# A changed order of VectorE's work and of the first weight loads in the first norm, an early activation, and a feed-forward bias loaded in four quarters

## What was changed

The function table is loaded by a small activation before the first norm. In the first norm VectorE copies the transposes and evicts the value projection ahead of the later tile's statistics, and two tiles' statistics go around the query eviction of every fourth turn. `wv` is issued after the second tile has landed, `wq` and `wk` after the fifth. In stage c each quarter of the bias has its own semaphore: the first quarter is issued behind the first residual chunk, the other three behind the fourth chunk.

```diff
--- before.py
+++ after.py
@@ -195,7 +195,7 @@
              "rcp", "zn", "zx0", "zx1", "zx2", "ones", "bn", "st", "lnv", "rs", "neg", "nmr", "ap",
              "tp_mm", "tp_cp",
              "xq0", "xq1", "xt0", "xt1", "xs0", "xs1", "xr0", "xr1", "xr2", "xr3",
-             "mt0", "mt1", "xa_mm", "gate", "gexp", "wx", "wt_mm", "wt_cp", "cst", "cstb", "lag", "fbx", "fbz", "fba",
+             "mt0", "mt1", "xa_mm", "gate", "gexp", "wx", "wt_mm", "wt_cp", "cst", "cstb", "lag", "fbx0", "fbx1", "fbx2", "fbx3", "fbz", "fba", "warm",
              "xl0", "xl1", "xl2", "xl3", "xc0", "xc1", "xc2", "xc3", "x2s0", "x2s1",
              "wob", "wfb", "wv", "wq", "wk", "bt",
              "wol0", "wol1", "wol2", "wol3", "wfl0", "wfl1", "wfl2", "wfl3",
@@ -379,9 +379,6 @@
             i, og = c_unit(c)
             if c == 0:
                 e.wait_ge(S["pp_mm"], unit_b(s, NB))
-                for q in range(4):
-                    e.dma_start(B["fbx"][:, q * 512:(q + 1) * 512],
-                                D_["fb"].ap()[:, q * 512:(q + 1) * 512]).then_inc(S["fbx"], 16)
             if c == 32:
                 e.wait_ge(S["pp_mm"], unit_c(s, 16))
                 e.dma_start(B["fbz"][:, :], D_["fb"].ap()).then_inc(S["fbz"], 16)
@@ -392,6 +389,9 @@
             e.wait_ge(S[f"x2s{i % 2}"], 16 * (8 * s + i // 2 + 1))
             e.dma_start(c_chunk(B, c), D_["x2"].ap()[s][i][:, og * 512:(og + 1) * 512]
                         ).then_inc(S[f"cc{c % 8}"], 16)
+            for q in {0: (0,), 3: (1, 2, 3)}.get(c, ()):
+                e.dma_start(B["fbx"][:, q * 512:(q + 1) * 512],
+                            D_["fb"].ap()[:, q * 512:(q + 1) * 512]).then_inc(S[f"fbx{q}"], 16)
             if c == 3:
                 second_transpose(s, 14)
                 second_transpose(s, 15)
@@ -419,7 +419,7 @@
 def load_first_weights(e, B, D_, S, early=False):
     e.dma_start(B["wv"][:, :], D_["wv"].ap()[0].rearrange("p c o -> p (c o)")).then_inc(S["wv"], 16)
     if early:
-        e.wait_ge(S["xl2"], 16)
+        e.wait_ge(S["xl0"], 32)
     for w in ("wq", "wk"):
         e.dma_start(B[w][:, :], D_[w].ap()[0].rearrange("p c o -> p (c o)")).then_inc(S[w], 16)
 
@@ -429,8 +429,8 @@
     i, og = c_unit(c)
     fb = B["fbx" if c < 48 else "fbz"]
     e.wait_ge(S[f"cc{c % 8}"], 16 * (8 * s + c // 8 + 1))
-    if c == 0:
-        e.wait_ge(S["fbx"], 64 * (s + 1))
+    if c < 16 and c % 4 == 0:
+        e.wait_ge(S[f"fbx{og}"], 16 * (s + 1))
     if c == 48:
         e.wait_ge(S["fbz"], 16 * (s + 1))
     e.tensor_tensor(c_chunk(B, c), c_chunk(B, c), fb[:, og * 512:(og + 1) * 512],
@@ -448,7 +448,7 @@
     e.dma_start(B["idb"][:, :], D_["idf"].ap()).then_inc(S["cstb"], 16)
     for k in range(2):
         e.memset(ones_columns(B, k), 1.0).then_inc(S["ones"], 1)
-    e.wait_ge(S["xl0"], 16)
+    e.wait_ge(S["xl1"], 16)
     load_first_weights(e, B, D_, S, early=True)
     e.wait_ge(S["ap"], 16)
     e.dma_start(B["lag"][:, :], D_["lag"].ap()).then_inc(S["lag"], 16)
@@ -596,6 +596,9 @@
 
 def scalar_program(e, B, D_, S):
     e.wait_ge(S["cst"], 32)
+
+    e.activation(B["gt"][:, 176:177], B["cst"][:, CST_EPS:CST_EPS + 1], AF.Exp).then_inc(S["warm"], 1)
+    e.wait_ge(S["warm"], 1)
     for i in range(NT):
         if i >= 4:
             e.wait_ge(S["tp_mm"], 4 * (i - 3))
@@ -789,15 +792,22 @@
     first_stats(1)
     n = 0
     for i in range(NT + 1):
-        if i + 2 < NT:
-            first_stats(i + 2)
         for g in range(4 if i < NT else 0):
             e.wait_ge(S["tp_mm"], 4 * i + g + 1)
             e.tensor_copy(B["xnT"][:, i * D + g * 512:i * D + (g + 1) * 512],
                           B["ptp"][g][:, 0:512]).then_inc(S["tp_cp"], 1)
-        for _ in range((3 if i % 4 == 0 else 1) if i else 0):
+        if i:
             evict(e, 0, -1, n, B, S)
             n += 1
+
+        if (i < 4 or i % 4 != 1) and i + 2 < NT:
+            first_stats(i + 2)
+        if i and i % 4 == 0:
+            evict(e, 0, -1, n, B, S)
+            if i + 3 < NT:
+                first_stats(i + 3)
+            evict(e, 0, -1, n + 1, B, S)
+            n += 2
     for s in range(NSEQ):
         if s:
             for n in range(len(GROUPS[-1])):
```

## The program it belongs to

```python
# x: (16, 2048, 2048) float32; 16 heads of 128
def layer(x):
    x = x + attention(layernorm(x))
    return x + ffn(layernorm(x))

def attention(x):            # causal, with an ALiBi slope for each head
    q, k, v = x @ Wq.T, x @ Wk.T, x @ Wv.T
    s = clip(q @ k.T / sqrt(128), -1024, 1024) + slope[h] * j + causal
    return (softmax(s) @ v) @ Wo.T

def ffn(x):                  # a linear layer with bias, and 8 LoRA experts of rank 16, top 2
    base = x @ W.T + b
    top, idx = top_k(x @ gate_w.T + gate_b, 2)
    return base + sum over idx of softmax(top) * ((x @ A[e].T) @ B[e])
```

## The kernel as it stood

| what | value |
|---|---|
| time, median of 3 runs | 2853.25 us (2847.69 to 2857.54) |
| the profiled execution | 2864.74 us, span of its slowest core 2863.2 us |
| spans of the eight cores | 2837.0 to 2863.2 us |
| TensorE (PE) busy | 2729.3 us, 95% |
| VectorE (DVE) busy | 1535.5 us, 54% |
| ScalarE (ACT) busy | 1030.0 us, 36% |
| GpSimd (POOL) busy | 418.1 us, 15% |
| PE in the chain that ended last | 85% |
| mean granted TensorE clock, by core | 0.986 to 0.990 |

### One profiled run, no edit

One profiled execution on the slowest core, in us unless ns is written; L12 is line 12 of the kernel. 1 busy time (PEld: TensorE's weight loads), 2 busy tenths in 40 slices (PEclk: granted clock), 3 DMA queues, 4 the chain that ended last, 5 costly groups with the idle time before them and its releaser, 6 DMA issues.

```text
span 2863.2 us, 56926 instructions; the slowest of 8 cores (2837.0 to 2863.2 us)
## 1 busy us (share of the span) xinstructions
PE 2729.3 (95%) x17752; PEld 1588.9 (55%) x18020; DVE 1535.5 (54%) x3560; ACT 1030.0 (36%) x2129; POOL 418.1 (15%) x844
## 2 busy tenths in 40 slices
PE   5899999999999899989999999999999988998999
PEld 4556666666664444434456666666666544444444
DVE  6566677766666644421124556666666664443211
ACT  4366665544444412200003554444444452121000
POOL 0011110111112100043311111001110120002332
PEclk9999999999999999999999999999999999999999
DMA  8446666655656487687632222222221257877653
GB/s 228 94 100 123 128 129 134 108 82 72 98 77 133 112 206 204 162 230 217 174 106 51 44 43 39 40 40 40 42 38 25 40 153 132 212 202 199 173 155 123
DMA packets 266528, 336.82 MB, mean 118 GB/s; under 512 B 180480, under 2 KB 180608, under 8 KB 255744
## 3 DMA queue, kind: packets, MB, share of 16 engines
q1 hardware_dynamic: 214976, 155.35, 24.9%
q0 software_dynamic: 28224, 110.70, 20.6%
q10 hardware_dynamic: 23040, 67.12, 6.3%
HBM read 284.41 MB, written 92.27 MB: 132 GB/s over the span
## 4 chain that ended last, share of the span: by engine, by line
PE 85%; DVE 5%; DMA 5%; issue 3%; SPq 1%; ACT 1%; POOL 1%; DVEq 0%; another core or an unknown queue 0%; ACTq 0%; POOLq 0%
PE pp L950 29%; PE pp L946 15%; PE pp L891 14%; PE pp L873 12%; PE pz L1004 7%; PE ps L1017 5%; PE pp L897 1%; PE pz L912 1%; DMA zTt<-xm1t 1%; DMA wvt<-wv 1%; DMA xb1t<-x 1%; DVE bs1t L637 1%; SPq L339 1%; DMA zTt<-xm0t 1%; DMA cx5t<-x2d 0%
## 5 line engine op out<-in xcount | busy, mean ns | idle before, releaser
L946 PE MATMUL pp<-wvt,xnTt 128*128 128x256 bf16 x4096 | 513.0, 275 | 13.9 <-DMA wvt<-wv 10.1
L950 PE MATMUL pp<-xnTt,wqt 128*128 128x512 bf16 x2048 | 516.4, 379 | 8.0 <-DMA wqt<-wq 5.7
L950 PE MATMUL pp<-xnTt,wkt 128*128 128x512 bf16 x2048 | 516.4, 379 | 3.1
L891 PE MATMUL pp<-wft,zTt 128*128 128x512 bf16 x2010 | 467.1, 384 | 21.3 <-DVE cx0t L686 14.1
L873 PE MATMUL pp<-wot,zTt 128*128 128x512 bf16 x1996 | 456.9, 381 | 10.7 <-DVE x2r1t L675 4.5
L946 PEld LDWEIGHTS pp<-wvt,xnTt 128*128 128x128 bf16 x4096 | 400.1, 99 | 78.8 <-issue 11.8
L891 PEld LDWEIGHTS pp<-wft,zTt 128*128 128x128 bf16 x2048 | 201.6, 99 | 265.2 <-issue 31.1
L873 PEld LDWEIGHTS pp<-wot,zTt 128*128 128x128 bf16 x2048 | 198.7, 98 | 236.2 <-issue 15.5
L950 PEld LDWEIGHTS pp<-xnTt,wqt 128*128 128x128 bf16 x2048 | 198.8, 98 | 186.8 <-issue 6.3
L950 PEld LDWEIGHTS pp<-xnTt,wkt 128*128 128x128 bf16 x2048 | 198.6, 98 | 183.7
L833 DVE TENSOR_SCALAR sp1t<-ps 128x512 f32<-128x512 f32 (+3 forms) x384 | 220.9, 575 | 108.3 <-PE ps L1017 81.8
(11 more groups left out here) (199 smaller groups left out, 2966.1 us busy)
## 6 DMA issues: line engine op xcount, KB each, us to landing
wvt<-wv POOLq DMA_DIRECT2D x16, 1024.0 KB, 10.0
wqt<-wq POOLq DMA_DIRECT2D x32, 512.0 KB, 5.9
wkt<-wk POOLq DMA_DIRECT2D x32, 512.0 KB, 6.3
wot<-wobd POOLq DMA_DIRECT2D x32, 512.0 KB, 7.9
x2d<-x2r0t ACTq DMA_DIRECT2D x16, 1024.0 KB, 6.1
x2d<-x2r1t ACTq DMA_DIRECT2D x16, 1024.0 KB, 7.0
wft<-wfbd POOLq DMA_DIRECT2D x32, 512.0 KB, 8.7
xq0t<-x SPq DMA_DIRECT2D x8, 1024.0 KB, 7.4
```

Source lines behind the costliest of these rows:

```text
L891: e.matmul(pp[:, :], B["zT"][:, z:z + 128], B["wf"][:, og * 8192 + dc * 512:og * 8192 + (dc + 1) * 512], start=(dc == 0), stop=False)
L946: r = e.matmul(pp[:, 0:256], B["xnT"][:, o:o + 128], B["wv"][:, dc * 256:(dc + 1) * 256], start=(dc == 0), stop=(dc == NDC - 1))
L950: r = e.matmul(pp[:, :], B["w" + kind][:, dc * DH:(dc + 1) * DH], tokens, start=(dc == 0), stop=(dc == NDC - 1))
```

## Forecast, written ahead of the run

TensorE, busy for 95% of the span, was taken as the bound, so only its idle time could be won: 9 us in the first norm plus 3 in stage c, 12 us or 0.4%, giving 2841 us, range 2833 to 2851.

## Measured

The edit cost 0.72% of the run time.

The kernel after takes 2880.49 us, the median of 18 runs, and the kernel before, measured as often beside it, 2856.44 us. The ratio is 1.0072, with a 95% interval of 1.0052 to 1.0092 (it leaves out runs disturbed from outside, in both kernels). The prediction was 2841 us: the change made the kernel slower by 0.7% where 0.4% faster was forecast.

What follows compares the result with a forecast made beforehand.

Steps and rivals of the forecast that it cites:

- Stage c gains 2.5 us in one sequence and 0.5 in the other: Stage c: first eviction some 5 us earlier, most lost again at the fifth chunk; 3 us together.
- strongest way to the other side: Late wq and wk, and earlier feed-forward weights delaying the fifth chunk: about 2856 us; slower by over 0.3% had chance 0.04.
- In sequence 0 the eviction of the fifth chunk waits for TensorE by 2.98 us only: Stage c, sequence 0: this 2.98 us wait limits the gain; 2.5 us stay there.
- The first eviction, earlier through the new order of the bias: Start of stage c: one bias quarter ahead instead of four cuts TensorE's 7.76 us wait; 3 us stay in both sequences.
- TensorE's idle time between 52.6 and 98.6 us: First norm, two turns of four tiles: copies first cut idle from 7.9 to about 1.5 us, gaining 6.4, plus about 1 later.
- The fifth tile lands earlier: First norm: with wq and wk held back it lands before 34.4 us; after their late landing, 1.5 us counted.
- the first norm as a whole: First norm, all its terms together: a gain of about 9 us.
- The table load of 1.28 us: First norm, ahead of 52.6 us: the load is hidden behind DMA arrivals, which set the pace.

Runs made afterwards that it cites:

- the bias part alone: Kernel before with only the bias quarters changed: one issued at the first chunk, three at the fourth, own semaphores; ratio 1.0022 (0.9985 to 1.0059).

## Afterwards

### Why the prediction was wrong

The main cause of the slowdown is a DMA that the diff does not touch. Stage c is the feed-forward, 64 units of 128 by 512, run once in each of a core's two sequences. GpSimd runs its bias adds, and behind the fourth of them, in its program order, it issues 2 MB of feed-forward weights. With the bias coming in quarters the adds run earlier, and the weights go out while the transpose of tile 14 is still in flight: 13.5 us into the stage on the mean, and the transpose lands at 23.3. Before, they went out at 17.0 us, just after the transpose had landed at 16.1. The transpose then takes 16.7 us on the mean instead of 10.0, up to 28.9, TensorE waits 11.3 us for it where it had not waited, and a stage c takes 252.9 us instead of 249.2, twice in a run. Holding the weights back until the transposes had landed, with all else of the change in place, brought stage c to 249.2 us. Sending them early in the kernel before, with nothing else changed, took it to 266.6 us and the kernel to 1.0149 of before.

The weights are not the only thing that delays the transpose. With them held back it still landed at 20.7 us, 4.6 us later than before; with the last three bias quarters moved behind the transposes it landed at 14.9. So the new order of the bias on SyncE's queue makes the larger part of the delay, and that part alone uses up what the earlier first eviction had won. The weights add the last 2.6 us, and some 1 us of other waits (TensorE waits 1.2 us for the eighth chunk, against 0.2 with the weights held back). That is the 3.7 us by which stage c is longer than before.

The Trainium skill, "DMA: Bandwidth & Descriptors", section "Issuing engines are not separate DMA queues", says that DMAs issued by different engines run on the same 16 DMA engines and interleave. The trace agrees: with the weights issued by GpSimd 3.3 us behind SyncE's transpose (mean of 16), the transpose took 29.5 us on the mean, against 10.0 where they went out after its landing.

Point by point:

- *Stage c gains 2.5 us in one sequence and 0.5 in the other, because the first eviction comes some 5 us earlier and most of that is lost again at the fifth chunk.* Wrong, and the step that turned the sign. That the first eviction comes some 5 us earlier was right: the wait fell from 7.0 to 0.9 us. That most is lost again was right too, but not where it was expected: TensorE did not wait for the fifth chunk at all, as the wait for tile 14 came first. The sum took the transposes as fixed, and they were slowed. Instead of 3 us gained, 2 x 3.7 = 7.4 us were lost. The prediction named the earlier weights in its strongest way to the other side, but for the fifth chunk only, and put the whole of that way at 2856 us, with a chance of 4% for a slowdown of over 0.3%.
- *In sequence 0 the eviction of the fifth chunk waits for TensorE by 2.98 us only.* The number is VectorE's idle time and not the slack of the chunk. GpSimd's bias add of that chunk began at 1238.66 us and took 1.26, so it ended 1.6 us ahead of the eviction at 1241.48. The room was smaller than read.
- *The first eviction, earlier through the new order of the bias, leaves 3 us in the two sequences together.* With the weights held back it left nothing: stage c takes 249.2 us, exactly as before, though the wait for the first eviction is 6 us shorter. TensorE meets the same queue a little later, as a wait of 8.6 us for tile 14.
- *TensorE's idle time between 52.6 and 98.6 us falls from 7.9 to 1.5 us, for 6.4 us and 1 more.* Wrong, and the largest term of the sum: it is 8.35 us on core 0. The waits for VectorE's copies did go, as forecast; the sum left out that ScalarE's norm would then be what TensorE waits for. For the first tile of the next group of four, the statistics (2.47 us) now start behind the eviction of a value projection, and ScalarE's norm (2.10 us and four small steps) and the transposes follow in series. Two waits of 4.2 us took the place of seven of up to 1.4 us, and a group takes 23.5 us (core 0) instead of 22.9 (core 4). With VectorE's order alone in the kernel before, the last query projection started only 1.4 us earlier than before.
- *The fifth tile lands earlier, and with the late weights 1.5 us are left.* The tile did land earlier, at 28.7 us instead of 32.9 (means of the cores), but the term is wrong in sign. With the value weights `wv` issued at 13.6 us instead of 10.2 the first value projection starts at 28.1 us instead of 25.8, and the first query projection at 46.4 instead of 45.1. VectorE's order alone had it at 44.2. So the other two edits of the first norm, weights and table load together, cost some 2 us; they were not run apart. When TensorE goes on behind its wait for the second `wv`, at 121.9 us after and 122.3 before, the first norm as a whole has gained 0.3 us, where 9 were forecast.
- *The table load of 1.28 us is hidden.* Right. The first tile is normalised 1.2 us earlier with it gone from the path (14.9 us before, 13.8 after, means of the cores), but the first value projection does not profit: on core 0 TensorE waits 6.89 us for `wv` ahead of it.

What stays open is the size. The means over the cores and timed runs moved by what the trace accounts for: 2853.6 us after, and 2847.2 us over the eight cores of the profiled execution before, 6.4 us more. The slowest core of each run, which is the metric, moved by 0.72%, some 20 us. Stage c on single cores took 259.9 and 266.0 us after, at most 254.9 before, which is the kind of tail that a slowest-of-eight picks up. But the level of the kernel before also moves between comparisons, by half of the 20 us: its median, over the runs that the ratio counts, was 2855.0 us in this one and 2866.6 and 2865.8 us in the two later ones, in which the bias part alone measured 1.0022 and the early weights 1.0149. The whole change was measured in the first only. How much of the 20 us is the tail, and how much differs between comparisons, was not settled.

### What to carry to other kernels

When a change lets an engine run earlier, list what that engine's program issues next: a DMA that is held back only by its place in program order moves along, and may meet traffic that it used to miss. Give a large prefetch a gate of its own, here the completion of the transposes; that alone took stage c from 252.9 back to 249.2 us. And two engines that are each some 80% busy in a pipeline (TensorE 38.09 and VectorE 36.78 of 46.00 us here) are no proof of idle time to be had: follow one tile through all engines and add up the chain.

### What the runs showed of the hardware

A DMA transpose of one 128 by 2048 tile took much longer beside other traffic. On the mean of 16 it took 10.0 us from issue to landing in the kernel before; 14.5 us with three bias quarters straight ahead of it; 16.7 us with 2 MB of weights 7 us behind its issue besides; 29.5 us where the weights started some 3 us behind it. It also holds the queue that issues it: 8.74 and 1.49 us for the two transposes on core 4 before, 15.99 and 18.60 us on core 4 beside the early weights. In these rows no later load of that queue starts in that time.

TensorE's clock in the first norm went with how its idle time was spread. Busy time by stage of the kernel after, core 0, around the end of the 4.2 us wait (the column behind POOL's is the granted clock):

```profile
60.00:66.00 6.00, 1.82 (x19) 1.42 (x16) 5.83 (x14) 2.88 (x5) 0.00 (x0) 1.00 0.54 173
66.00:67.00 1.00, 1.00 (x12) 1.00 (x13) 0.83 (x3) 0.00 (x0) 0.00 (x0) 0.63 0.00 0
67.00:68.00 1.00, 1.00 (x9) 0.88 (x8) 1.00 (x4) 0.79 (x4) 0.00 (x0) 0.50 0.44 66
68.00:69.00 1.00, 1.00 (x7) 0.69 (x6) 0.19 (x1) 0.95 (x1) 0.00 (x0) 0.50 0.78 262
69.00:70.00 1.00, 1.00 (x8) 0.77 (x7) 0.00 (x0) 1.00 (x1) 0.00 (x0) 0.67 1.00 393
70.00:72.00 2.00, 2.00 (x12) 1.03 (x11) 1.34 (x3) 0.14 (x1) 0.00 (x0) 1.00 0.45 176
```

After the one long wait the clock is at 0.50, the level of 1.2 GHz, from 67 to 69 us, and back at 1.00, 2.4 GHz, from 70. From 52.6 to 98.6 us the mean is 0.89 or 0.93 on all eight cores, and it was 1.00 on all eight before, with seven short waits that add up to 9.3 us (core 4) instead of two with 8.4 us (core 0). With VectorE's order alone changed it is 0.89 or 0.93 on all eight too. So gathering the idle time into fewer, longer gaps cost clock where about the same idle time in small pieces had not.
